# Placing a GELU behind the SiLU of the gate in one ScalarE stop of a Mamba scan kernel

## The chip, the cores and the metric

The kernel runs on one core of a Trainium2 chip. The metric is the device time of one execution, in microseconds (us). The engines are named as in the profile: PE is TensorE (PEld its weight loads), DVE is VectorE, ACT is ScalarE, POOL is GpSimd, SP is SyncE, whose queue issues the DMAs.

## The reference, cut to what matters

One layer adds a Mamba block and a gated feed-forward block to its input, for 4 batches of 512 steps and 512 features.

```python
xn = _layernorm(x, axis=-1)
# Mamba: DI = 1024 channels, N = 16 states per channel, R = 128
proj = einsum('blh,eh->bel', xn, Win);  hs, gate = proj[:, :DI], proj[:, DI:]
hs = _silu(causal_conv(hs, Wconv, 4 taps) + bconv)
dt_in, Bm, Cm = split(einsum('bdl,pd->blp', hs, Wx))
dt = softplus(dt_in @ Wdt.T + bdt);  A = -exp(A_log)
h_t = exp(A * dt_t) * h_(t-1) + dt_t * B_t * hs_t      # for every channel and state
y_t = sum over the 16 states of h_t * C_t
y = (y + hs * D) * _silu(gate)
attn = einsum('bdl,hd->blh', y, Wout)
# feed-forward: HID = 2048, operands rounded to fp8
ffn = qdot(gelu(qdot(xn, w_gating[0])) * qdot(xn, w_gating[1]), w_linear)
out = x + attn + ffn
```

## The kernel before

The program has two parts. `block_a` (the first 242 us) normalises x, projects and convolves it, makes dt and writes to memory what the scan needs. `block_b`, where the change is, does the scan, the gate, the feed-forward and the output projections.

`block_b` runs 32 units in a row: 4 batches b times 8 tiles k of 128 channels. `run_units` writes out the units k = 0 to 3 of the first batch, loops over the middle and writes out the last four. Each engine has its own program, and its order is written by hand; semaphores join the engines. In a unit there are 16 states, n = 0 to 15, and for each one:

- ACT makes `da` = exp(A dt) into one of four PSUM banks (`SLOTS` = 4, line 887). Before state n it waits until DVE has left state n - 4 (`state_left`, line 715): by the scan, if the state is in `POOLED` = (0, 2, 5, 7, 10, 12), and otherwise by the product that follows the scan.
- POOL makes `dbu` (line 928) into one of eight buffers. Three states later it multiplies a POOLED state by C in place (`hp`, line 936), for which it waits for that state's scan.
- DVE scans (line 982). Behind the scan of state n it multiplies state n - 1 by C (`times_c`, line 951), unless that state is one of the POOLED.
- PE transposes and adds the products into `yT` (line 1103), and fits the other matmuls between the states: feed-forward (`ffn`, 1061), gate (1073), output halves (1025) and the linear one (1082). They share two banks, `mm`.

Beside the states ACT makes two stops in which it changes its function table. Before the exp of n = `SWITCH` = 6, in every unit but the first, it copies `y_t` (line 856), makes `sg` = silu of the gate of the unit before (877), and loads the exp table again (878). Before the exp of n = `GELU` = 2, in the units k = 1 to 5, it makes the GELU of the feed-forward tiles of the unit before (867), in place in `gate_bf`, and loads the exp table again (868). These are three tiles of 512 columns (`HIDS`), in the unit k = 5 four.

DVE uses the GELU at n = `GELU_USED` = 4 in the same units: `gate_bf` times `up_bf` (line 997, both bf16), and at n = 5 the clamp to fp8 into `act8` (1002). At n = `GATED` = 7 it multiplies `yT` by `sg` (957). At n = 4 of the units k = 1 to 3 (b > 0) it also adds an output half to `acc` (969), and in the unit k = 5 another one (963).

ACT copies the results of the feed-forward matmuls from PSUM to `gate_bf` and `up_bf` behind the exps from n = `FFN_COPIED` on (line 895): n = 10 to 15 in the units k = 0 to 3, and n = 8 to 15 in the unit k = 4. The first copy of a unit waits for `act8` of the unit before, since it overwrites what DVE reads.

Of the kernel before, what the change touches and what calls it, by code (L numbers as in the profile page):

```python
# [18 lines left out]
ACT = mybir.ActivationFunctionType  # L19
# [25 lines left out]
SLOTS = 4  # L45
WINS = 4
DTS = 4
SWITCH, GATED, GELU = 6, 7, 2
DBUS = 8
POOLED = (0, 2, 5, 7, 10, 12)  # L50
POOL_LAG, PE_LAG = 3, 4
# [10 lines left out]
HIDS = (3, 3, 3, 3, 4)  # L62
FFN_UNITS, MOST = len(HIDS), max(HIDS)
# [5 lines left out]
MADE = {group[:2]: k for k in OUT_A_LIN for group in OUT_A_LIN[k]}  # L69
OUT_A_ADDED = {(5, 4): 0, (5, 15): 1, (6, 4): 2, (7, 4): 3}  # L70
LIN_COPIED = {(5, 15): 0, (6, 12): 1, (6, 15): 2, (7, 13): 3}
GELU_USED = (4, 4, 4, 4, 4)
BACK = 4


# [548 lines left out]
def block_b(nc, xT, win_gate, wout, outT, ident, neg_a, ahead, dram):  # L624
# [10 lines left out]
    with ExitStack() as ctx:  # L635
        def sb(name, shape, dt=F32):
            return ctx.enter_context(nc.sbuf_tensor(name, shape, dt))
# [4 lines left out]
        def sem(name):  # L642
            return ctx.enter_context(nc.semaphore(name))
# [18 lines left out]
        gate_bf = sb("gate_bf", [P, MOST, L], BF16)  # L662
# [25 lines left out]
        ffn_mm, ffn_copied, gelu_ready = sem("ffn_mm"), sem("ffn_copied"), sem("gelu_ready")  # L688
# [8 lines left out]
        def ffn_groups(b, k):  # L697

            return b * (2 * HID // P) + 2 * sum(HIDS[:k])
# [15 lines left out]
        def state_left(u, n):  # L715

            if n in POOLED:
                return scanned, u * N + n + 1
            return prod_ready, u * M + OWN.index(n) + 1

        def unit_loads(b, k):

            return b * (16 * KU // 2) + 16 * (k // 2) + 16

        def run_units(eng, body):

            for k in range(HT):
                body(0, k, True)
            with eng.Fori(0, B - 1) as b:
                for k in range(HT, KU):  # L730
                    body(b, k, False)
                for k in range(HT):
                    body(b + 1, k, False)
            for k in range(HT, KU):
                body(B - 1, k, False)
# [115 lines left out]
        @block.scalar  # L851
        def _(act):
            def sum_of(u, k):

                act.wait_ge(hp_used, u * Y + Y + HPS)
                nc.scalar.activation(y_t[:, :], yT[k % 2][:, :], ACT.Copy).then_inc(y_t_ready, 1)

            def body(b, k, opening):
                u = b * KU + k
                before = (k - 1) % KU  # L860
                first = opening and k == 0
                for n in range(N):
                    if n == GELU and 1 <= k <= FFN_UNITS:

                        act.wait_ge(ffn_copied, ffn_groups(b, k))
                        tiles = gate_bf[:, 0:HIDS[k - 1], :]
                        nc.scalar.activation(tiles, tiles, ACT.Gelu_apprx_tanh).then_inc(gelu_ready, 1)  # L867
                        nc.scalar.preload_act_table_set("natural_log_exp_and_others")  # L868
                    if n == SWITCH and first:
                        nc.scalar.activation(ident_bf[:, :], ident[:, :], ACT.Copy).then_inc(ident_bf_ready, 1)  # L870
                    if n == SWITCH and not first:

                        sum_of(u - 1, before)
                        act.wait_ge(gate_mm, u)
                        if not (opening and k == 1):
                            act.wait_ge(y2_ready, u - 1)
                        nc.scalar.activation(sg[:, :], mm[plan[(before, "gate", 0)][0]][:, :], ACT.Silu).then_inc(sg_ready, 1)
                        nc.scalar.preload_act_table_set("natural_log_exp_and_others")


                    if n == 0:
                        act.wait_ge(unit_loaded[k % 2], unit_loads(b, k))
                    if n >= SLOTS:
                        act.wait_ge(*state_left(u, n - SLOTS))
                    elif not first:
                        act.wait_ge(*state_left(u - 1, n - SLOTS + N))
                    nc.scalar.activation(da[n % SLOTS][:, :], unit[:, k % 2, 0, :], ACT.Exp,  # L887
                                         scale=neg_a[:, k, n:n + 1]).then_inc(da_ready, 1)
                    if k < FFN_UNITS and 0 <= n - FFN_COPIED[k] < 2 * HIDS[k]:

                        at = n - FFN_COPIED[k]
                        if at == 0 and not first:
                            act.wait_ge(act8_ready, b * FFN_UNITS + k)
                        act.wait_ge(ffn_mm, ffn_groups(b, k) + at + 1)
                        nc.scalar.activation((gate_bf, up_bf)[at % 2][:, at // 2, :], mm[plan[(k, "ffn", at)][0]][:, :],  # L895
                                             ACT.Copy).then_inc(ffn_copied, 1)
                    if (k, n) in LIN_COPIED:
                        h = LIN_COPIED[k, n]
                        act.wait_ge(lin_mm, b * HT + h + 1)
                        act.wait_ge(out_b_mm, b * HT + HT)  # L900
                        nc.scalar.activation(ffn_bf[:, h, :], mm[plan[(MADE["lin", h], "lin", h)][0]][:, :], ACT.Copy).then_inc(lin_copied, 1)

            run_units(act, body)

            act.wait_ge(gate_mm, B * KU)
            act.wait_ge(y2_ready, B * KU - 1)
            nc.scalar.activation(sg[:, :], mm[plan[(KU - 1, "gate", 0)][0]][:, :], ACT.Silu).then_inc(sg_ready, 1)
            sum_of(B * KU - 1, KU - 1)
# [32 lines left out]
        def _(dve):  # L941
# [24 lines left out]
            def add_second_half(b, h, bank):  # L966
                dve.wait_ge(out_b_mm, b * HT + h + 1 + HT)
                dve.wait_ge(out_a_added, b * HT + h + 1)
                nc.vector.tensor_tensor(acc[:, h, :], bank[:, :], acc[:, h, :], ALU.add).then_inc(out_b_added, 1)

            def body(b, k, opening):
                u = b * KU + k
                first = opening and k == 0
                for n in range(N):
# [16 lines left out]
                    if k < HT and n == OUT_B_ADDED[k] and not opening:  # L991
                        add_second_half(b - 1, k, mm[plan[(k, "out_b", k)][0]])
                    if 1 <= k <= FFN_UNITS and n == GELU_USED[k - 1]:

                        tiles = gate_bf[:, 0:HIDS[k - 1], :]
                        dve.wait_ge(gelu_ready, b * FFN_UNITS + k)
                        nc.vector.tensor_tensor(tiles, tiles, up_bf[:, 0:HIDS[k - 1], :], ALU.mult).then_inc(act_bf_ready, 1)  # L997
                    if 1 <= k <= FFN_UNITS and n == GELU_USED[k - 1] + 1:

# [195 lines left out]
```

## Time and profile before

| | |
|---|---|
| median of 3 runs | 1196.52 us (1195.93 to 1202.73) |
| the run profiled | 1195.93 us |
| its span in the profile | 1194.1 us |
| first scan / last scan of block_b | 242.6 us / about 1173 us |
| mean granted TensorE clock | 0.906 |

The span runs from the first instruction to the last, and 1.8 us of the run lie around it. In the profile, the busy time of an engine is the union of its instructions; an instruction's row stands under the line of kernel.py. A row of the timeline with xN joins N instructions that follow each other, and what stands in brackets is the idle time ahead of it and who ended it. Instructions of POOL, DVE and ACT that follow without a pause overlap by some 0.1 us, so the distance between two starts is a little under the duration.

### The profile page before, as it was taken

To read this page: it belongs to the slowest core of one execution; us is meant where nothing else is said; L and a number is where in the kernel's file an instruction comes from. 1 tells how busy PE (TensorE), PEld (TensorE's weight loads), DVE (VectorE), ACT (ScalarE), POOL (GpSimd) and SP (SyncE) were. 2 spreads that over 40 slices of the span, in tenths; PEclk is the share of its full clock that TensorE was granted. 3 is DMA by queue.
4 is the path that set the end of the run, shared out by engine and by line. 5 is a ranking of instruction groups with operands and counts; after the bars stand their busy time and mean duration, and the time that the engine had idled before them with its cause. 6 is when DMAs were issued, how large, how long until landed. Compare 5 with 4: busy or idle time off the path is not lost.

```text
span 1194.1 us, 17013 instructions
## 1 busy us (share of the span) xinstructions
PE 939.8 (79%) x4294; PEld 580.9 (49%) x4304; DVE 1070.6 (90%) x1205; ACT 786.1 (66%) x1117; POOL 987.8 (83%) x783
## 2 busy tenths in 40 slices
PE   4979889666777797877686979786879788777888
PEld 3646556234444454544444545444545444444554
DVE  7867878579999999999999999999999999999994
ACT  4888877656777655767675557676746567777551
POOL 5342534499999999999798999998989999999992
PEclk9999999868878899988988998888979899989999
DMA  8566758871111218332112183221202921212100
GB/s 282 205 245 220 276 194 303 335 282 46 56 50 35 80 61 285 126 111 71 55 34 74 44 322 110 82 71 56 80 27 92 321 95 61 69 44 71 37 1 36
DMA packets 53187, 150.53 MB, mean 126 GB/s; under 512 B 5728, under 2 KB 14048, under 8 KB 50016
## 3 DMA queue, kind: packets, MB, share of 16 engines
q1 hardware_dynamic: 53088, 149.41, 35.9%
q8 instruction: 38, 0.62, 0.2%
q14 instruction: 61, 0.50, 0.1%
HBM read 111.37 MB, written 38.01 MB: 125 GB/s over the span
## 4 chain that ended last, share of the span: by engine, by line
POOL 56%; issue 15%; DVE 4%; PE 2%; ACT 1%; POOLq 1%; DVEq 0%
POOL dbu L928 43%; POOL hp L936 13%; DVE gate_bf L997 1%; DVE hp L982 1%; DVE da L982 1%; PE mm L1025 1%; DVE prod L951 1%; PE da L1025 1%; POOLq L927 0%; PE yT L1103 0%; POOLq L933 0%; ACT gate_bf L867 0%; ACT da L887 0%; ACT L868 0%; ACT L867 0%
## 5 line engine op out<-in xcount | busy, mean ns | idle before, releaser
L887 ACT ACTIVATE da<-unit,neg_a 128x512 f32<-128x512 f32 x512 | 341.6, 686 | 306.9 <-DVE prod L951 296.7
L928 POOL TENSOR_TENSOR dbu<-unit,b_head 128x512 f32<-128x512 f32 x384 | 501.3, 1338 | 11.3 <-issue 5.8
L982 DVE TENSOR_TENSOR_SCAN da<-da,dbu 128x512 f32<-128x512 f32 x320 | 383.1, 1218 | 10.8 <-POOL dbu L928 7.8
L1103 PE MATMUL yT<-ident,prod 128*128 128x128 f32 x1280 | 222.2, 302 | 186.0 <-DVE prod L951 184.7
L1103 PEld LDWEIGHTS yT<-ident,prod 128*128 128x128 f32 x1280 | 158.1, 152 | 312.8 <-DVE prod L951 283.8
L982 DVE TENSOR_TENSOR_SCAN hp<-da,dbu 128x512 f32<-128x512 f32 x192 | 231.8, 1207 | 30.3 <-ACT da L887 16.7
L936 POOL TENSOR_TENSOR hp<-hp,c_head 128x512 f32<-128x512 f32 x160 | 205.3, 1283 | 35.6 <-DVE hp L982 35.3
L928 POOL TENSOR_TENSOR dbu<-unit,b_all 128x512 f32<-128x512 f32 x128 | 160.6, 1282 | 0.0
L1061 PE MATMUL mm<-xn_b,w_sb 128*128 128x512 fp8e4 x512 | 145.2, 425 | 6.2 <-ACT gate_bf L895 5.9
L951 DVE TENSOR_TENSOR prod<-da,c_head 128x512 f32<-128x512 f32 x224 | 149.3, 667 | 0.0
L1103 PE MATMUL yT<-ident,hp 128*128 128x128 f32 x768 | 129.3, 296 | 0.0
L1073 PE MATMUL mm<-xnT_b,wgate 128*128 128x512 f32 x256 | 127.5, 598 | 0.3
L1025 PE MATMUL mm<-y,wout_sb 128*128 128x512 f32 x240 | 111.8, 593 | 0.1
L1103 PEld LDWEIGHTS yT<-ident,hp 128*128 128x128 f32 x768 | 102.3, 155 | 0.0
L286 POOL TENSOR_TENSOR hs_lo<-hs,hs_hi 128x512 fp32r<-128x512 f32 x32 | 43.5, 1364 | 69.8 <-ACT hs_hi L465 69.8
L289 POOL TENSOR_TENSOR dt_du<-dt_du,hs 128x512 f32<-128x512 f32 x32 | 41.2, 1287 | 53.8 <-DVE dt_du L405 53.5
L1061 PEld LDWEIGHTS mm<-xn_b,w_sb 128*128 128x128 fp8e4 x512 | 53.7, 109 | 65.7 <-issue 33.2
L350 DVE SCALAR_TENSOR_TENSOR conv<-proj,cols_sb,conv 128x511 f32<-128x511 f32 (+2 forms) x96 | 71.5, 747 | 8.4 <-ACT conv L446 6.0
L1082 PE MATMUL mm<-act,w_sb 128*128 128x512 fp8e4 x256 | 65.2, 389 | 0.0
L951 DVE TENSOR_TENSOR prod<-da,c_all 128x512 f32<-128x512 f32 x96 | 64.4, 672 | 0.0
L520 PE MATMUL proj<-xnT_lo,win_hi 128*128 128x512 f32 x128 | 55.8, 436 | 8.2 <-ACT xnT L427 4.3
L1025 PEld LDWEIGHTS mm<-y,wout_sb 128*128 128x128 f32 x240 | 42.9, 190 | 38.9 <-issue 36.7
(107 smaller groups left out, 1303.0 us busy)
## 6 DMA issues: line engine op xcount, KB each, us to landing
unit<-unit_d SPq DMA_DIRECT2D x32, 768.0 KB, 4.3
unit_d<-dt_du SPq DMA_DIRECT2D x32, 512.0 KB, 2.7
wf<-in_wffn SPq DMA_DIRECT2D x12, 1024.0 KB, 5.9
c_head<-bc_d SPq DMA_DIRECT2D x24, 512.0 KB, 5.7
b_head<-bc_d SPq DMA_DIRECT2D x18, 512.0 KB, 5.5
unit_d<-hsd SPq DMA_DIRECT2D x32, 256.0 KB, 4.3
w_sb<-w_d SPq DMA_DIRECT2D x64, 128.0 KB, 3.4
wgate<-in_win_gate SPq DMA_DIRECT2D x32, 256.0 KB, 2.6
```

What stands on the lines that cost most here:

```text
L350: ins = nc.vector.scalar_tensor_tensor(out=conv[:, k % 2, back:L], in0=proj[k % 3][:, 0:L - back], scalar=cols_sb[:, k, C_TAP + TAPS - 1 - ...
L520: nc.tensor.matmul(bank, hi, low, start=start, stop=False)
L887: nc.scalar.activation(da[n % SLOTS][:, :], unit[:, k % 2, 0, :], ACT.Exp, scale=neg_a[:, k, n:n + 1]).then_inc(da_ready, 1)
L928: nc.gpsimd.tensor_tensor(dbu[:, n % DBUS, :], unit[:, k % 2, 1, :], b_all[n // NS][:, n % NS, :], ALU.mult).then_inc(dbu_ready, 1)
L936: nc.gpsimd.tensor_tensor(hp[:, i % HPS, :], hp[:, i % HPS, :], c_all[m // NS][:, m % NS, :], ALU.mult).then_inc(hp_ready, 1)
L951: nc.vector.tensor_tensor(prod[:, slot, :], da[n % SLOTS][:, :], c_all[n // NS][:, n % NS, :], ALU.mult).then_inc(prod_ready, 1)
L982: nc.vector.tensor_tensor_scan(state, da[n % SLOTS][:, :], dbu[:, n % DBUS, :], 0.0, ALU.mult, ALU.add).then_inc(scanned, 1)
L1025: return nc.tensor.matmul(bank[:, :], wout_sb[:, c, h * P:(h + 1) * P], y2[:, c, :], start=(c == first), stop=(c == KU // 2 - 1))
L1061: ins = nc.tensor.matmul(bank[:, :], wffn[:, k % 2, j, f, s, :].bitcast(FP8), xn8[:, f, :].bitcast(FP8), start=(f == 0), stop=(f == HT - 1))
L1073: ins = nc.tensor.matmul(bank[:, :], wgate[:, k % 2, c * P:(c + 1) * P], xnT[:, c, :], start=(c == 0), stop=(c == 3))
L1082: ins = nc.tensor.matmul(bank[:, :], wlin[:, i, h * P:(h + 1) * P].bitcast(FP8), act8[:, i, :].bitcast(FP8), start=(i == 0), stop=(i == HI ...
L1103: ins = nc.tensor.matmul(yT[k % 2][:, t * P:(t + 1) * P], product[:, t * P:(t + 1) * P], ident[:, :], start=False, stop=last, is_transpose ...
```

## The change

The GELU of the feed-forward leaves its own stop at n = 2. It comes to stand in the stop at n = 6, between the silu of the gate and the load of the exp table. The condition `before < FFN_UNITS` selects the same units, k = 1 to 5. The wait for `ffn_copied` moves with it. DVE takes the GELU at n = 7 in place of n = 4, and so the clamp at n = 8 in place of n = 5; at n = 7 it stands ahead of the gate's product (957).

```diff
-SWITCH, GATED, GELU = 6, 7, 2
+SWITCH, GATED = 6, 7
...
-GELU_USED = (4, 4, 4, 4, 4)
+GELU_USED = (7, 7, 7, 7, 7)
...
                 for n in range(N):
-                    if n == GELU and 1 <= k <= FFN_UNITS:
-
-                        act.wait_ge(ffn_copied, ffn_groups(b, k))
-                        tiles = gate_bf[:, 0:HIDS[k - 1], :]
-                        nc.scalar.activation(tiles, tiles, ACT.Gelu_apprx_tanh).then_inc(gelu_ready, 1)
-                        nc.scalar.preload_act_table_set("natural_log_exp_and_others")
...
                         nc.scalar.activation(sg[:, :], mm[plan[(before, "gate", 0)][0]][:, :], ACT.Silu).then_inc(sg_ready, 1)
+                        if before < FFN_UNITS:
+                            act.wait_ge(ffn_copied, ffn_groups(b, k))
+                            tiles = gate_bf[:, 0:HIDS[before], :]
+                            nc.scalar.activation(tiles, tiles, ACT.Gelu_apprx_tanh).then_inc(gelu_ready, 1)
                         nc.scalar.preload_act_table_set("natural_log_exp_and_others")
```

## Rows read from the trace of the kernel before

**Rows 1.** The page, section 1: the span and each engine's busy time.
```profile
span 1194.1 us, 17013 instructions
PE 939.8 (79%) x4294; PEld 580.9 (49%) x4304; DVE 1070.6 (90%) x1205; ACT 786.1 (66%) x1117; POOL 987.8 (83%) x783
```
**Rows 2.** The page, section 4: the chain that ended last, by engine.
```profile
POOL 56%; issue 15%; DVE 4%; PE 2%; ACT 1%; POOLq 1%; DVEq 0%
```
**Rows 3.** Stretches, busy us: unit k = 2 and unit k = 6 of b = 1.
```profile
531.90:562.00 30.10, 24.07 (x113) 14.63 (x113) 29.01 (x32) 21.28 (x30) 27.88 (x23) 0.89 0.20 67
657.10:682.40 25.30, 23.51 (x127) 14.42 (x125) 25.16 (x30) 14.50 (x21) 24.69 (x21) 1.00 0.10 30
```
**Rows 4.** Waits within block_b (242.6 to 1173.3): us in total, times, longest.
```profile
ACT da L887 <- DVE prod L951: 296.7, 225, 3.8
...
POOL hp L936 <- DVE hp L982: 35.3, 37, 2.9
...
DVE hp L982 <- ACT da L887: 16.7, 15, 1.5
```
**Rows 5.** Groups by line within block_b: count, then busy us and mean ns.
```profile
L997 DVE TENSOR_TENSOR gate_bf<-gate_bf,up_bf 128x1536 bf16<-128x1536 bf16 (+1 forms) x20 | 52.4, 2620 | 0.0
L1002 DVE TENSOR_SCALAR act<-gate_bf 128x1536 fp8e4<-128x1536 bf16 (+1 forms) x20 | 34.1, 1703 | 0.0
```
**Rows 6.** Single lines: shortest, median and longest duration in ns, first and last start.
```profile
L997 DVE TENSOR_TENSOR gate_bf<-gate_bf,up_bf x20: 1090/2334/4711, 277.9 to 1099.6; 128x1536 bf16<-128x1536 bf16 x16, 128x2048 bf16<-128x2048 bf16 x4
...
L1002 DVE TENSOR_SCALAR act<-gate_bf x20: 1534/1662/1929, 284.2 to 1103.5; 128x1536 fp8e4<-128x1536 bf16 x16, 128x2048 fp8e4<-128x2048 bf16 x4
```
**Rows 7.** Timeline of ACT in a unit k = 2: start, us, instruction.
```profile
531.02 1.28 ACT L867 ACT_TABLE_LOAD   x1
532.32 1.49 ACT L867 ACTIVATE gate_bf<-gate_bf 128x1536 bf16<-128x1536 bf16 x1
...
535.12 1.92 ACT L887 ACTIVATE da<-unit,neg_a 128x512 f32<-128x512 f32 x3
...
538.40 0.58 ACT L856 ACTIVATE y_t<-yT 128x512 f32<-128x512 f32 x1
...
542.20 1.30 ACT L887 ACTIVATE da<-unit,neg_a 128x512 f32<-128x512 f32 x2
```
**Rows 8.** Timeline of DVE in the same unit.
```profile
535.93 1.22 DVE L982 TENSOR_TENSOR_SCAN hp<-da,dbu 128x512 f32<-128x512 f32 x1 [1.09 <-ACT da L887]
...
539.90 0.67 DVE L951 TENSOR_TENSOR prod<-da,c_head 128x512 f32<-128x512 f32 x1
540.49 0.68 DVE L969 TENSOR_TENSOR acc<-mm,acc 128x512 f32<-128x512 f32 x1
541.08 2.33 DVE L997 TENSOR_TENSOR gate_bf<-gate_bf,up_bf 128x1536 bf16<-128x1536 bf16 x1
543.34 1.21 DVE L982 TENSOR_TENSOR_SCAN hp<-da,dbu 128x512 f32<-128x512 f32 x1
...
545.05 1.66 DVE L1002 TENSOR_SCALAR act<-gate_bf 128x1536 fp8e4<-128x1536 bf16 x1
```
**Rows 9.** Timeline of POOL in the same unit.
```profile
538.86 3.75 POOL L928 TENSOR_TENSOR dbu<-unit,b_head 128x512 f32<-128x512 f32 x3
544.63 1.27 POOL L936 TENSOR_TENSOR hp<-hp,c_head 128x512 f32<-128x512 f32 x1 [2.02 <-DVE hp L982]
545.86 3.22 POOL L928 TENSOR_TENSOR dbu<-unit,b_head 128x512 f32<-128x512 f32 x2
```
**Rows 10.** Timeline of ACT: first copy of a unit k = 4, GELU of a unit k = 5.
```profile
607.20 0.60 ACT L895 ACTIVATE gate_bf<-mm 128x512 bf16<-128x512 f32 x1 [0.84 <-DVE act L1002]
...
623.22 1.91 ACT L867 ACTIVATE gate_bf<-gate_bf 128x2048 bf16<-128x2048 bf16 x1
```
**Rows 11.** Timeline of DVE, the GELU's product in a unit k = 5.
```profile
631.82 4.48 DVE L997 TENSOR_TENSOR gate_bf<-gate_bf,up_bf 128x2048 bf16<-128x2048 bf16 x1
```
**Rows 12.** Timeline of POOL at the same place.
```profile
631.51 3.70 POOL L928 TENSOR_TENSOR dbu<-unit,b_head 128x512 f32<-128x512 f32 x3
```

## The prediction, made before the changed kernel ran

> **What bounds the kernel now.** I read the page's busy times first. DVE leads with 90% of the span, POOL follows with 83%, and ACT, the engine that the change relieves, has 66% [rows 1]. The chain that ended last names POOL for 56% and ACT for 1% [rows 2]. Neither view says yet what a microsecond on DVE costs. The stretches do: a unit k = 2 lasts 30.1 us with DVE busy for 29.0, and a unit k = 6, which has no GELU, lasts 25.3 us with DVE busy for 25.2 [rows 3]. The units that hold the GELU are the long ones, and DVE fills them. The waits give the direction [rows 4]: ACT waits 296.7 us for DVE's products, so it is early nearly always; POOL's `hp` waits 35.3 us for DVE's scans; DVE waits 16.7 us for ACT, at 15 places of about 1.1 us each. The reader should see that DVE sets the pace in the GELU units, that POOL stands close behind it, and that ACT's idle time is worth nothing. ACT matters by one thing: for how long it is away from its exps at a stretch. It has four banks, so its lead over DVE is a few states at most.
>
> **Part 1: the stop at n = 2 goes.** From its table load to the next exp it takes 535.12 - 531.02 = 4.10 us [rows 7], and DVE's scan behind it came 1.09 us late [rows 8]. That is one of the 15 waits of together 16.7 us [rows 4]. In the other 5 of the 20 GELU units something else made DVE late there. With the stop gone, nothing else at n = 2 is in ACT's way: **-16.7 us**.
>
> **Part 2: the stop at n = 6 grows.** Today it takes 542.20 - 538.40 = 3.80 us from the copy to the exp [rows 7]. To it come the GELU and one table load more, if silu and this GELU need different tables: a load with its step is 532.32 - 531.02 = 1.30 us, so load and GELU are 4.10 - 1.30 = 2.80 us. One of the four loads of a unit is saved, 20 x 1.28 = 25.6 us of ACT [rows 7], but this is time in which ACT would wait for DVE. What counts is when exp 6 comes. It waits for nothing that moves: the stop starts when DVE has left state 1, as now. In the unit shown it would start at 542.20 + 2.80 = 545.00. A scan starts 535.93 - 535.12 = 0.81 us behind the start of its exp, so at 545.81. DVE arrives there early, since GELU product and clamp no longer stand at n = 4 and 5, where they cover the silu stop today. It is free at 541.08, scans state 5 and multiplies state 4 (545.05 - 543.34 = 1.71, of which 0.59 is the product, by 540.49 - 539.90), and is ready at 542.79 [rows 8]. DVE stands still for 3.02 us. The unit has an `acc` addition at n = 4 (540.49 to 541.08), as 9 of the 20 have; the three units k = 1 to 3 of the first batch and the four units k = 4 have none and stand 0.59 us longer, 3.61 us. In the four units k = 5 the addition is there, but the GELU takes 1.91 in place of 1.49 [rows 7, 10]: 3.44 us. Sum: 9 x 3.02 + 7 x 3.61 + 4 x 3.44 = **+66.2 us**. The bounds: with one table for both functions 1.30 us less in each unit, +40; and no less than that, as nothing else can hide the rest: POOL has its `dbu` ready at n = 6, being ahead of DVE there.
>
> A row and a rule differ here. The row shows 1.30 us for a switch, from the load's start to the activation's [rows 7]. The Trainium skill, ScalarE: Activation LUTs, section What ACT_TABLE_LOAD costs, gives 1283 ns for the load, which agrees with the row's 1.28, and adds 1380 ns of drain, 2.66 us in total; by that the grown stop would be 1.36 us longer in each unit and the time some 27 us higher, about 1270. The rows show no such pause ahead of a load.
>
> **Part 3: the GELU's product (L997) moves to n = 7.** Its 20 take 52.4 us, 2.62 each [rows 5], and the single ones lie between 1.09 and 4.71 [rows 6], so they wait for something. In the unit shown it starts at 541.08, POOL's three `dbu` end at 542.61, and it ends at 543.41, 0.80 later [rows 8, 9]: bf16 operations of DVE and POOL's exclude each other, and it got in only when POOL's burst was over. In a unit k = 5 POOL's burst ends at 635.21 and the product at 636.30, 1.09 later for four tiles [rows 11, 12]. The clamp (L1002) shows the other outcome: it starts at 545.05, just behind the restart of POOL at 544.63 (which had waited for scan 5), gets in when that one `hp` ends at 545.90, and ends 0.81 later, and POOL's two `dbu` behind it take 3.22 us, where three take 3.75 without it [rows 8, 9]. Its 20 take 1.70 us each [rows 5], with nothing above 1.93 [rows 6]. After the change the product has the clamp's place: POOL is again idle and waiting (from scan 5 on it has `hp` and two `dbu` to do, 3 x 1.23 = 3.7 us, and DVE needs 0.59 + 3.0 + 2 x 1.12 = 5.8 us to the end of scan 7), restarts at the end of scan 7, and the product follows it by one product of 0.59, as the clamp now does. I give it the clamp's durations, 34.1 us for 20: **-18.3 us**. The bound above: it misses that gap and waits out POOL's burst, which is there `hp` and three `dbu`, 3 x 1.23 + 1.27 = 4.96 from the restart: 4.95 - 0.42 + 0.81 = 5.3 us each, 107 us in place of 34.
>
> **Part 4: the clamp moves to n = 8.** It starts 0.42 + 1.6 (the product) + 0.59 (the gate's product) + 1.12 (scan 8) = 3.7 us behind POOL's restart. POOL's `hp`, pause of 0.8 and three `dbu` have ends at 4.5 and 5.75 us. So it takes 1.6 us if it gets in at the first, 2.9 if at the second. Both outcomes occur: the product at 631.82 went by two such ends between `dbu` [rows 11, 12], and the shortest, 1.09, can have waited 0.3 only [rows 6]. I take the middle, 2.25: 45.0 - 34.1 = **+11 us**, between -2 and +24.
>
> **Part 5: the copy in the unit k = 4.** The first copy, behind exp 8, waits for the clamp, as now [rows 10]; but the clamp then stands at n = 8, and exp 9 is queued behind that copy on ACT. DVE needs it at once: copy 0.6 [rows 10] and exp 1.92 / 3 = 0.64 [rows 7], 1.2 us each: 4 x 1.2 = **+4.9 us**. In the other units the copy follows exp 10, so DVE has exps 9 and 10 in hand and nothing waits. PE's matmuls for the later copies also wait for that copy (two banks): at worst the pause eats all that PE has to spare in a unit, 30.1 - 24.1 = 6 us [rows 3], and the exps between the late copies come that much later, 4 x 6 = +24; I take nothing, as PE's work at that place is less than a unit's. The gate's product moves behind L997 and nobody waits for it soon.
>
> **Sum.** -16.7 + 66.2 - 18.3 + 11 + 4.9 = +47 us. The profiled run is the one of 1195.93 us, 0.6 below the median: 1195.9 + 47.1 = **1243 us**.
>
> **Rivals.** (a) The two functions share a table. No row shows one behind the other. It would take 20 x 1.30 = 26 us off: 1217. (b) The product misses POOL's gap: up to 20 x 3.65 = 73 us more, 1316; with half of them, 1280. Twenty clamps in that place speak against it, that the product reads two tensors for it. (c) PE's late copies hold the exps of the unit k = 4: 1267. (d) On the other side: one load fewer per GELU unit comes back, since ACT's exps set the pace. This decides if ACT's lead at n = 6 is enough to cover 6.6 us. Then 20 x 1.30 come off: 1170. For it speaks that DVE does wait for ACT, 16.7 us; against it the 296.7 us that ACT waits. It is the rule of the Trainium skill, same page, section Table sets: the hidden batching unit: batch activations by set, each switch less is time won. (e) The stop is hidden, since POOL's chain (56%) is the pace: no change, 1196. POOL's 35.3 us of waits for DVE speak against it.
>
> **How the numbers follow.** Forecast 0.66, (a) 0.08, (b) 0.12, (c) 0.06, (d) 0.04, (e) 0.04. The forecast's own range is 1230 to 1256, from part 4's bounds. The range of 8 in 10 runs from (a) to (b) with half: 1216 to 1280; it leaves out (d), (e) and the rest of (b). 1% of this kernel is 12 us, about what a measurement tells from no change. Faster by over 1% is (d), 0.04. Within 1% are (e) and a remnant of (a), 0.06. Slower is the rest, 0.90.
>
> **What would show it.** Right: DVE's waits for ACT's `da` grow from 16.7 to some 65 to 70 us, about 3.0 to 3.6 at n = 6 of each GELU unit; ACT has 20 table loads fewer; L997 takes 1.6 to 1.9 us each; a unit k = 2 lasts 31 to 33 us. Wrong: 40 loads fewer (a); L997 near 5 us (b); ACT copies that wait for PE in the units k = 4 (c); DVE's wait for ACT below 20 us (d or e).

## The result, and the profile after

The changed kernel takes 1241.68 us (median of 4 runs, 1240.76 to 1244.25) against 1197.99 us before (4 runs). The ratio is 1.0363, with a 95% interval of 1.0325 to 1.0399. The profiled run has a span of 1238.5 us, 44.4 more than before.

The page of the changed kernel, section 1, answers to [rows 1]:
```profile
PE 936.5 (76%) x4304; PEld 581.2 (47%) x4304; DVE 1053.9 (85%) x1205; ACT 761.0 (61%) x1097; POOL 995.9 (80%) x783
```
ACT has 20 instructions less, the table loads, and 25 us less to do; DVE has 17 us less to do. Both work less, and the kernel is slower. The loss stands in the waits within `block_b`, which answer to [rows 4]:
```profile
ACT da L885 <- DVE prod L949: 254.8, 190, 5.7
...
ACT gate_bf L893 <- DVE act L1000: 79.4, 16, 7.9
POOL hp L934 <- DVE hp L980: 77.4, 49, 6.3
DVE da L980 <- ACT da L885: 69.5, 29, 3.4
ACT gate_bf L893 <- PE mm L1059: 16.3, 31, 1.4
...
DVE hp L980 <- ACT da L885: 8.9, 5, 3.3
...
DVE acc L961 <- PE mm L1023: 8.4, 4, 2.4
```
Three more rows of the same view of the kernel before, for comparison:
```profile
ACT gate_bf L895 <- DVE act L1002: 3.5, 4, 1.0
DVE acc L963 <- PE mm L1025: 2.9, 4, 0.8
...
DVE da L982 <- ACT da L887: 2.3, 5, 0.8
```
DVE's two rows of waits for ACT come to 78.4 us. Before, the same two came to 16.7 and 2.3, 19.0 us in all. ACT now waits 79.4 us for the clamp ahead of its copies, where before it waited 3.5 us. Its copies also wait longer for PE's matmuls: 16.3 us for those into `gate_bf` and 15.3 for those into `up_bf`, 2.4 and 4.1 before. The groups of DVE's two GELU operations answer to [rows 5], and the single-line view of the product to [rows 6]:
```profile
L995 DVE TENSOR_TENSOR gate_bf<-gate_bf,up_bf 128x1536 bf16<-128x1536 bf16 (+1 forms) x20 | 38.8, 1940 | 0.0
L1000 DVE TENSOR_SCALAR act<-gate_bf 128x1536 fp8e4<-128x1536 bf16 (+1 forms) x20 | 30.6, 1531 | 0.0
```
```profile
L995 DVE TENSOR_TENSOR gate_bf<-gate_bf,up_bf x20: 1654/1669/6124, 283.4 to 1147.3; 128x1536 bf16<-128x1536 bf16 x16, 128x2048 bf16<-128x2048 bf16 x4
```
The product is cheaper than before (38.8 us for 52.4), and all but one of its 20 take 1.65 to 1.94 us.

Now the long stop itself, in a unit k = 2. ACT's timeline answers to [rows 7]:
```profile
549.60 0.58 ACT L856 ACTIVATE y_t<-yT 128x512 f32<-128x512 f32 x1
550.20 1.28 ACT L871 ACT_TABLE_LOAD   x1
551.49 0.60 ACT L871 ACTIVATE sg<-mm 128x512 f32<-128x512 f32 x1
552.11 1.28 ACT L875 ACT_TABLE_LOAD   x1
553.40 1.49 ACT L875 ACTIVATE gate_bf<-gate_bf 128x1536 bf16<-128x1536 bf16 x1
554.91 1.28 ACT L876 ACT_TABLE_LOAD   x1
556.20 2.52 ACT L885 ACTIVATE da<-unit,neg_a 128x512 f32<-128x512 f32 x4
```
The stop lasts 556.20 - 549.60 = 6.60 us, which is the 3.80 of before and 2.80 more. DVE's timeline beside it answers to [rows 8], and POOL's to [rows 9]:
```profile
553.42 0.66 DVE L949 TENSOR_TENSOR prod<-da,c_head 128x512 f32<-128x512 f32 x1
556.93 1.23 DVE L980 TENSOR_TENSOR_SCAN da<-da,dbu 128x512 f32<-128x512 f32 x1 [2.85 <-ACT da L885]
...
559.76 1.67 DVE L995 TENSOR_TENSOR gate_bf<-gate_bf,up_bf 128x1536 bf16<-128x1536 bf16 x1
```
```profile
554.96 1.29 POOL L934 TENSOR_TENSOR hp<-hp,c_head 128x512 f32<-128x512 f32 x1
...
559.34 1.27 POOL L934 TENSOR_TENSOR hp<-hp,c_head 128x512 f32<-128x512 f32 x1 [0.64 <-DVE hp L980]
560.58 1.98 POOL L926 TENSOR_TENSOR dbu<-unit,b_head 128x512 f32<-128x512 f32 x1
```
DVE stands still for 2.85 us at n = 6, then scans states 6 and 7. The end of scan 7 restarts POOL (559.34), which had been idle for 0.64 us only. The product starts 0.42 us behind it and gets in when that `hp` ends (560.61), and POOL's next `dbu` is held for it (1.98 us in place of 1.3).

In the units k = 4 there are two more waits. DVE and ACT there:
```profile
631.41 1.23 DVE L980 TENSOR_TENSOR_SCAN da<-da,dbu 128x512 f32<-128x512 f32 x1 [1.32 <-ACT da L885]
...
637.56 1.22 DVE L980 TENSOR_TENSOR_SCAN hp<-da,dbu 128x512 f32<-128x512 f32 x1 [1.49 <-ACT da L885]
```
```profile
630.20 0.60 ACT L893 ACTIVATE gate_bf<-mm 128x512 bf16<-128x512 f32 x1 [6.58 <-DVE act L1000]
...
636.26 0.60 ACT L893 ACTIVATE up_bf<-mm 128x512 bf16<-128x512 f32 x1 [2.23 <-PE mm L1059]
```
The first is part 5 of the prediction: exp 9 stands behind the copy that waits for the clamp. The second comes later from the same copy. PE's next matmul waited for that copy, ACT's fourth copy waits 2.23 us for PE, and the exp queued behind it is late for scan 12.

### The profile page after: what moved, and what is told of

It is laid out like the page before. It is cut to its first block, busy times and chain, and to the rows that moved or that the text cites. A ratio compares the mean times of both kernels' runs of the same rounds, so it can differ in the third digit from the quotient of the medians.

```text
span 1238.5 us, 17003 instructions
## 1 busy us (share of the span) xinstructions
PE 936.5 (76%) x4304; PEld 581.2 (47%) x4304; DVE 1053.9 (85%) x1205; ACT 761.0 (61%) x1097; POOL 995.9 (80%) x783
## 4 chain that ended last, share of the span: by engine, by line
POOL 53%; issue 17%; DVE 4%; ACT 3%; PE 3%; POOLq 1%; DVEq 0%
POOL dbu L926 41%; POOL hp L934 12%; DVE da L980 1%; DVE gate_bf L995 1%; PE mm L1023 1%; DVE prod L949 1%; DVE hp L980 1%; PE yT L1101 1%; PE da L1023 1%; ACT gate_bf L875 1%; ACT L876 1%; ACT L875 1%; ACT L871 1%; PE mm L1080 0%; POOLq L925 0%
## 5 line engine op out<-in xcount | busy, mean ns | idle before, releaser
L926 POOL TENSOR_TENSOR dbu<-unit,b_head 128x512 f32<-128x512 f32 x384 | 496.0, 1327 | 7.0 <-POOLq L99 3.5
L1101 PE MATMUL yT<-ident,prod 128*128 128x128 f32 x1280 | 214.9, 296 | 127.9 <-DVE prod L949 127.1
L1101 PEld LDWEIGHTS yT<-ident,prod 128*128 128x128 f32 x1280 | 160.8, 150 | 242.1 <-DVE prod L949 186.4
L1059 PE MATMUL mm<-xn_b,w_sb 128*128 128x512 fp8e4 x512 | 166.7, 475 | 92.9 <-ACT gate_bf L893 92.9
L926 POOL TENSOR_TENSOR dbu<-unit,b_all 128x512 f32<-128x512 f32 x128 | 175.2, 1398 | 0.0
L1059 PEld LDWEIGHTS mm<-xn_b,w_sb 128*128 128x128 fp8e4 x512 | 59.4, 118 | 165.2 <-issue 142.9
L1101 PE MATMUL yT<-ident,hp 128*128 128x128 f32 x768 | 124.9, 289 | 0.0
L1101 PEld LDWEIGHTS yT<-ident,hp 128*128 128x128 f32 x768 | 98.2, 150 | 0.0
L893 ACT ACTIVATE gate_bf<-mm 128x512 bf16<-128x512 f32 x64 | 38.1, 595 | 96.4 <-DVE act L1000 79.4
L1080 PE MATMUL mm<-act,w_sb 128*128 128x512 fp8e4 x256 | 70.9, 414 | 15.4 <-DVE act L1000 15.4
```

The lines of the kernel that those rows point to most:

```text
L926: nc.gpsimd.tensor_tensor(dbu[:, n % DBUS, :], unit[:, k % 2, 1, :], b_all[n // NS][:, n % NS, :], ALU.mult).then_inc(dbu_ready, 1)
L1059: ins = nc.tensor.matmul(bank[:, :], wffn[:, k % 2, j, f, s, :].bitcast(FP8), xn8[:, f, :].bitcast(FP8), start=(f == 0), stop=(f == HT - 1))
L1080: ins = nc.tensor.matmul(bank[:, :], wlin[:, i, h * P:(h + 1) * P].bitcast(FP8), act8[:, i, :].bitcast(FP8), start=(i == 0), stop=(i == HI ...
L1101: ins = nc.tensor.matmul(yT[k % 2][:, t * P:(t + 1) * P], product[:, t * P:(t + 1) * P], ident[:, :], start=False, stop=last, is_transpose ...
```

## The experiments

The runs of the kernel before beside these experiments had medians of 1198.9 to 1200.0 us.

**The use alone, late.** The kernel before with one line changed, so that ACT keeps both stops.
```diff
-GELU_USED = (4, 4, 4, 4, 4)
+GELU_USED = (7, 7, 7, 7, 7)
```


> The kernel before, with DVE's use of the GELU alone moved, from n = 4 and 5 to n = 7 and 8; ACT keeps both stops. My theory: the loss of the change comes from the long stop of ACT, so most of it is not here. What is: the silu stop at n = 6 is no longer covered (0.2 us in 13 units, 0.8 in 7: 8 us), the copy in the units k = 4 waits for the clamp (5 to 10 us), the product meets POOL in the middle of its work, so its 20 may be cheaper or dearer by 20 us. 1200 to 1225 us, most likely 1213. Rival theory: the late place of DVE's use is what costs, not the stop; then 1235 to 1245 us, as the whole change.

Measured: 1253.2 us, ratio 1.048 (1.0422 to 1.0537). Both theories miss: it is slower than the whole change. The product takes 38.1 us more than before (90.5 for 52.4), the clamp 9.7 less, and DVE's waits for ACT grow by 16.6 us to 35.6; these three come to 45 of the 54 us. The product's group, then the timelines of DVE and POOL in a unit k = 2:
```profile
L997 DVE TENSOR_TENSOR gate_bf<-gate_bf,up_bf 128x1536 bf16<-128x1536 bf16 (+1 forms) x20 | 90.5, 4525 | 0.0
```
```profile
567.18 6.22 DVE L997 TENSOR_TENSOR gate_bf<-gate_bf,up_bf 128x1536 bf16<-128x1536 bf16 x1
```
```profile
565.18 2.53 POOL L928 TENSOR_TENSOR dbu<-unit,b_head 128x512 f32<-128x512 f32 x2
567.63 1.29 POOL L936 TENSOR_TENSOR hp<-hp,c_head 128x512 f32<-128x512 f32 x1
568.86 1.30 POOL L928 TENSOR_TENSOR dbu<-unit,b_head 128x512 f32<-128x512 f32 x1
570.08 2.51 POOL L928 TENSOR_TENSOR dbu<-unit,b_all 128x512 f32<-128x512 f32 x2
```
Without the long wait at n = 6, POOL is not idle when scan 7 ends. It goes from one burst (instructions without a pause between them) into the next, and the product, which starts at 567.18, waits until 572.59 and ends 0.81 later. So do 12 of the 20; the other 8 get in at the first end of a POOL instruction. That is rival (b) of the prediction: it would have been the outcome of the late use, had the long stop not emptied POOL's queue first. So the two halves of the change are not separable: the stop costs DVE its time at n = 6 and pays for the product's gap.

**One load more in the stop.**
```diff
                         if before < FFN_UNITS:
+                            nc.scalar.preload_act_table_set("natural_log_exp_and_others")
                             act.wait_ge(ffn_copied, ffn_groups(b, k))
```


> The changed kernel, with one more table load between silu and GELU, so that the stop is longer by one switch in each of 20 units and nothing else differs. My theory (each microsecond of the stop stands on DVE's path, and a switch costs the 1.30 us of the row): 1242 + 20 x 1.30 = 1268 us, and DVE's waits for ACT 78 + 26 = 104 us. By the figure of the Trainium skill for a switch (ScalarE: Activation LUTs, What ACT_TABLE_LOAD costs: 2.66 us) it would be 1295. Rival theory (the stop is partly hidden): under 1260.

Measured: 1257.1 us, ratio 1.0475 (1.0451 to 1.0499). DVE's waits for ACT:
```profile
DVE da L981 <- ACT da L886: 95.5, 29, 4.7
...
DVE hp L981 <- ACT da L886: 8.4, 6, 3.1
```
They come to 103.9 us, as expected: each load more adds (103.9 - 78.4) / 20 = 1.28 us to DVE's wait. The total grew by 15.4 only, not 26 (by 17.2 between the two profiled spans), so the time lies where the rival had put it, and the waits where the theory had. The product takes 34.3 us here (38.8 in the changed kernel, whose first product meets POOL and takes 6.12), and DVE's wait for PE at the `acc` addition at the end of the units k = 5 falls from 8.4 to 3.5 us. 25.5 - 4.5 - 4.9 = 16.1. That PE catches up in the longer pause would explain the second; no run tests it. The Trainium skill's 2.66 us for a switch (ScalarE: Activation LUTs, What ACT_TABLE_LOAD costs) is not what this run shows; the load's own 1283 ns there agree.

**One load less in the stop.**
```diff
                         sum_of(u - 1, before)
+                        if before < FFN_UNITS:
+                            nc.scalar.preload_act_table_set("gelu_apprx_tanh_and_others")
...
-                        nc.scalar.activation(sg[:, :], ..., ACT.Silu).then_inc(sg_ready, 1)
+                        nc.scalar.activation(sg[:, :], ..., ACT.Tanh).then_inc(sg_ready, 1)
```


> The changed kernel, with tanh in place of silu for the gate, loaded in the units k = 1 to 5 from the table that also holds the GELU, so that the stop has two loads in place of three (the gate's function is another one, and the output with it). My theory: 1242 - 26 = 1216 us, DVE's waits for ACT 78 - 26 = 52 us. It is the price that my rival (a) stood for. Rival theory (the number of loads does not matter, the place of the stop does): 1238 to 1245 us.

Measured: 1262.8 us, ratio 1.053 (1.0497 to 1.0563): a shorter stop, and 21 us more. Waits for ACT, and the product's group:
```profile
DVE da L982 <- ACT da L887: 40.4, 29, 2.0
...
DVE hp L982 <- ACT da L887: 6.2, 5, 3.1
```
```profile
L997 DVE TENSOR_TENSOR gate_bf<-gate_bf,up_bf 128x1536 bf16<-128x1536 bf16 (+1 forms) x20 | 97.0, 4852 | 0.0
```
The waits fell by 31.8 us, to 46.6. The product grew by 58.2, and the clamp fell by 7.3. With a wait of 1.4 us at n = 6 in place of 2.85 (unit k = 2), POOL is still in its burst when scan 7 ends, so this is the first experiment's collision again, in 14 of the 20 units.

**The stop at n = 2 alone, away.** The GELU itself is left out.
```diff
                         tiles = gate_bf[:, 0:HIDS[k - 1], :]
-                        nc.scalar.activation(tiles, tiles, ACT.Gelu_apprx_tanh).then_inc(gelu_ready, 1)
-                        nc.scalar.preload_act_table_set("natural_log_exp_and_others")
+                        act.sem_inc(gelu_ready, 1)
```


> The kernel before without the GELU and its two table loads at n = 2 (the GELU itself is left out, DVE multiplies the raw gate tiles at n = 4 as before). It measures part 1 of the prediction by itself. My theory: 1198 - 17 = 1181 us, give or take 8 for the product, whose meeting with POOL shifts; DVE waits for ACT 2 to 5 us. Rival theories: ACT's time counts in full, 20 x 4.1 = 82 us less (1116); or POOL sets the pace and nothing comes off (1198).

Measured: 1194.5 us, ratio 0.9966 (0.9941 to 0.9991). Waits for ACT and the product's group:
```profile
DVE da L981 <- ACT da L886: 2.2, 5, 0.8
```
```profile
L996 DVE TENSOR_TENSOR gate_bf<-gate_bf,up_bf 128x1536 bf16<-128x1536 bf16 (+1 forms) x20 | 66.7, 3335 | 0.0
```
Part 1's 16.7 us are there (19.0 became 2.2), but the product takes 14.3 us more. Where DVE now comes to it 1 us earlier within a burst of POOL whose end stays, it only waits longer (3.51 us in place of 2.33 in a unit k = 2). Only 4 us are left.

**Another instruction for the product.** In three of the four runs so far, the product's meeting with POOL decides. The next runs ask what makes the two exclude each other.
```diff
-                        nc.vector.tensor_tensor(tiles, tiles, up_bf[:, 0:HIDS[k - 1], :], ALU.mult).then_inc(act_bf_ready, 1)
+                        nc.vector.scalar_tensor_tensor(out=tiles, in0=tiles, scalar=1.0, in1=up_bf[:, 0:HIDS[k - 1], :],
+                                                       op0=ALU.mult, op1=ALU.mult).then_inc(act_bf_ready, 1)
```


> The kernel before, with the GELU's product written as a scalar_tensor_tensor (gate x 1.0 x up), the same numbers in another instruction. Theory now: the tensor_tensor on bf16 excludes POOL's two-input operations and waits until they leave it a gap, up to POOL's whole burst; the other form runs at one element per cycle and waits for nothing: 1.66 us for three tiles and 2.2 for four, whatever POOL does, 35 us for 20 in place of 52: 1199 - 17 = 1182 us, and POOL's operations beside it at their usual 1.23 apart. Rival theory: the bf16 product is slow for another reason (its place, a shared bank with POOL), and either form takes 2.6 us: 1199.

Measured: 1217.3 us, ratio 1.0144 (1.0124 to 1.0163), 17 us slower where 17 faster were expected. One product on DVE's timeline, and POOL beside it:
```profile
548.73 3.11 DVE L997 SCALAR_TENSOR_TENSOR gate_bf<-gate_bf,up_bf 128x1536 bf16<-128x1536 bf16 x1
```
```profile
546.51 3.72 POOL L928 TENSOR_TENSOR dbu<-unit,b_head 128x512 f32<-128x512 f32 x3
```
POOL's burst ends at 550.23, and the product ends 1.61 us later. This form runs at half the speed (1.61 us for 0.81) and waits just the same; its 20 take 73.8 us. My theory that the fast bf16 form is what excludes POOL falls.

The same edit was made in the first experiment (use late) and in the one with a load less, before this result was known.

> The first experiment (DVE's use at n = 7 and 8, both stops of ACT kept; 1253 us) with the product as scalar_tensor_tensor. Theory: all that the late use costs is the product's wait for POOL (90.5 us for 20), what else moves is the 8 us at n = 6 and the copy of the units k = 4: 1253 - 55 + 8 (a clamp that meets POOL again) = 1206 us. Rival theory: the late place costs by itself (the copies and PE's matmuls behind them): 1240 us or more.

Measured: 1265.3 us (single runs from 1255.5 to 1282.8), ratio 1.0537 (1.0449 to 1.0626).

> The changed kernel with tanh for silu and two loads in the stop (1263 us), with the product as scalar_tensor_tensor; the gate's function is another one. Theory: the shorter stop did give back 32 us of DVE's waits for ACT, and the product lost 58 by meeting POOL; with the product out of the way the first is seen alone: 1242 - 32 = 1210 us. Rival theory: the shorter stop itself makes it slower: 1240 us or more.

Measured: 1280.5 us, ratio 1.0684 (1.0655 to 1.0714). Both theories miss for the same reason: their 20 products take 97.6 and 113.1 us. Both times lie where the rival theories put them (1240 us or more), but they don't speak for those, since the product was not out of POOL's way as the experiments meant it to be.

**The gate's order turned, product and clamp at n = 5, slow form.**
```diff
-GELU_USED = (7, 7, 7, 7, 7)
+GELU_USED = (5, 5, 5, 5, 5)
...
                         sum_of(u - 1, before)
+                        if before < FFN_UNITS:
+                            act.wait_ge(ffn_copied, ffn_groups(b, k))
+                            tiles = gate_bf[:, 0:HIDS[before], :]
+                            nc.scalar.activation(tiles, tiles, ACT.Gelu_apprx_tanh).then_inc(gelu_ready, 1)
                         act.wait_ge(gate_mm, u)
...
-                    if 1 <= k <= FFN_UNITS and n == GELU_USED[k - 1] + 1:
+                    if 1 <= k <= FFN_UNITS and n == GELU_USED[k - 1]:
```
The GELU leaves its place behind the silu; the product is the scalar_tensor_tensor.

> A version that should beat both: one stop at n = 6, GELU ahead of silu, DVE's product and clamp both at n = 5, so that they fall into the time in which DVE waits for exp 6; product as scalar_tensor_tensor. Theory: of the 3.0 to 3.6 us at n = 6 product (1.66) and clamp (1.5 to 2.7) take the place, no wait at n = 2, no wait at n = 9 in the units k = 4: 1242 - 20 x 1.66 - 20 x 1.4 - 10 = 1171 us, 1165 to 1185. Rival theory (the stop's length costs wherever DVE's use stands): 1225 us or more.

Measured: 1239.7 us, ratio 1.0327 (1.0305 to 1.0349). DVE waits for ACT at n = 6 no more: the largest of its rows of waits for ACT comes to 2.3 us. But the products take 91.3 and 30.2 us by shape, 121.5 in all, the most of any run. So the time is the rival's (1225 us or more) and its reason, a wait for the long stop, is not there.

**One input of the product in PSUM.** The kernel with a load less (1262.8 us), tensor_tensor into bf16 again, with the second factor read from the PSUM bank of state 6, which holds other numbers than `up_bf`. The product is cut into tiles of 512 columns and stands one place earlier, ahead of the product of state 6.
```diff
+                        dve.wait_ge(scanned, u * N + n)
+                        for j in range(HIDS[k - 1]):
+                            ins = nc.vector.tensor_tensor(gate_bf[:, j, :], gate_bf[:, j, :], da[(n - 1) % SLOTS][:, :], ALU.mult)
+                        ins.then_inc(act_bf_ready, 1)
                     if n > 0 and n - 1 in OWN:
                         times_c(b, k, n - 1)
...
-                        nc.vector.tensor_tensor(tiles, tiles, up_bf[:, 0:HIDS[k - 1], :], ALU.mult).then_inc(act_bf_ready, 1)
```


> The changed kernel with tanh for silu and two loads in the stop (1263 us), with the GELU's product reading its second factor from PSUM (the bank of state 6, one tile of 512 at a time, in place of up_bf, so the feed-forward's numbers are others), one place earlier, ahead of the product of state 6. Theory now: a DVE operation waits for POOL's two-input operations if it needs a second read of SBUF, in whatever form; with one input in PSUM it doesn't. The product then takes 3 x 0.6 = 1.9 us beside a busy POOL (97 us for 20 become 40), the clamp some 8 us more, and the shorter stop is seen alone: 1263 - 57 + 8 = 1214 us. Rival theory (bf16 on DVE is excluded by POOL wherever its inputs lie, or the shorter stop costs by itself): 1250 us or more.

Measured: 1228.2 us, ratio 1.0257 (1.0212 to 1.0301). Groups of product and clamp, then DVE and POOL in one unit:
```profile
L1003 DVE TENSOR_SCALAR act<-gate_bf 128x1536 fp8e4<-128x1536 bf16 (+1 forms) x20 | 48.7, 2436 | 0.0
L989 DVE TENSOR_TENSOR gate_bf<-gate_bf,da 128x512 bf16<-128x512 bf16 x64 | 39.5, 675 | 0.0
```
```profile
585.45 1.86 DVE L989 TENSOR_TENSOR gate_bf<-gate_bf,da 128x512 bf16<-128x512 bf16 x3
...
589.56 2.53 DVE L1003 TENSOR_SCALAR act<-gate_bf 128x1536 fp8e4<-128x1536 bf16 x1
```
```profile
586.33 1.26 POOL L936 TENSOR_TENSOR hp<-hp,c_head 128x512 f32<-128x512 f32 x1
587.55 1.28 POOL L928 TENSOR_TENSOR dbu<-unit,b_head 128x512 f32<-128x512 f32 x1
588.78 2.49 POOL L928 TENSOR_TENSOR dbu<-unit,b_all 128x512 f32<-128x512 f32 x2
```
The product runs through POOL's whole burst and neither is held: three tiles in 1.86 us, POOL at its usual pace. The 20 products cost 39.5 us in place of 97.0. But the clamp behind it, which has a single input, in SBUF, now meets the burst and waits for its end (591.27, and ends 0.82 later): 48.7 us in place of 23.3. So 57.5 - 25.4 = 32 of the 49 us that I expected came off, and the run came down by 34.6.

**A gap for the product in POOL's program.** The kernel before, with one wait more on POOL.
```diff
+                    if 1 <= k <= FFN_UNITS and n == 8:
+                        pool.wait_ge(act_bf_ready, b * FFN_UNITS + k)
                     nc.gpsimd.tensor_tensor(dbu[:, n % DBUS, :], ...).then_inc(dbu_ready, 1)
```


> The kernel before with one wait more: in the units k = 1 to 5 POOL waits ahead of its dbu of n = 8 until the GELU's product (n = 4) is done, so that its burst of hp and three dbu has a gap where the product stands. Theory: the product waits for the dbu in flight at most, 1.0 to 1.3 us each in place of 2.6 (52 us become 24), POOL loses 1 us a unit of the 2 that it waits anyway: 1200 - 28 = 1172 us, 1168 to 1185. Rival theory (POOL sets the pace too, and gives back what DVE gains): 1195 us or more.

Measured: 1178.8 us, ratio 0.984 (0.9799 to 0.9882). The product, then POOL's waits:
```profile
L999 DVE TENSOR_TENSOR gate_bf<-gate_bf,up_bf 128x1536 bf16<-128x1536 bf16 (+1 forms) x20 | 34.6, 1732 | 0.0
```
```profile
POOL dbu L930 <- DVE gate_bf L999: 17.5, 18, 1.2
POOL hp L938 <- DVE hp L984: 11.9, 28, 2.0
```
The product falls by 17.8 us, to 34.6 where I had expected 24, and the run by 20.2. POOL's new wait of 17.5 us is paid with the 23.4 us that it no longer waits for DVE's scans (35.3 before).

**The one stop, GELU first, with such a gap.** The kernel of the turned order with the tensor_tensor product, and on POOL `pool.wait_ge(act8_ready, b * FFN_UNITS + k)` ahead of the `dbu` of n = 9.

> The one stop at n = 6 with the GELU ahead of the silu, DVE's product and clamp both at n = 5, and POOL waits ahead of its dbu of n = 9 until the clamp is done. Theory: product and clamp take 0.8 to 1.6 and 1 us, in the time in which DVE waits for exp 6 (3.0 to 3.6 us); no wait at n = 2, none at n = 9 of the units k = 4. What stays at n = 6 is under 1 us: 1200 - 17 + 16 - 21 - 14 = 1164 us, 1155 to 1180. Rival theory (the long stop costs its length wherever DVE's use stands): 1225 us or more.

Measured: 1182.0 us, ratio 0.9865 (0.9824 to 0.9906). DVE waits no more for ACT at n = 6, but the product still takes 60.4 us: the wait stands behind a `dbu` and an `hp` that the product meets. In the last run it stands one state earlier, at n = 8.

> The version before it (one stop, GELU first, product and clamp at n = 5; 1182 us), with POOL's wait for the clamp one state earlier, ahead of the dbu of n = 8, so that neither that dbu nor the hp behind it stands before the product. Theory: the product's 20 fall from 60 us to some 22 (0.95 each), and of the 2 us per unit so won about half comes back as a wait for exp 6, since the long stop (6.6 us) is then what ends last: 1182 - 20 x 0.8 = 1166 us, 1160 to 1177, DVE's waits for ACT 20 to 35 us. Rival theory (POOL, held for longer, gets behind and DVE waits for its dbu): 1180 us or more.

Measured: 1174.4 us, ratio 0.9789 (0.9759 to 0.9818), the fastest of all. DVE's waits, and the product:
```profile
DVE da L982 <- POOL dbu L928: 23.9, 53, 0.8
DVE hp L982 <- POOL dbu L928: 10.3, 13, 6.2
...
DVE da L982 <- ACT da L885: 6.5, 10, 1.0
```
```profile
L997 DVE TENSOR_TENSOR gate_bf<-gate_bf,up_bf 128x1536 bf16<-128x1536 bf16 (+1 forms) x20 | 33.7, 1686 | 0.0
```
The time is in the range expected, the account is not. The product takes 33.7 us, not 22. DVE's waits for ACT stay under 8 us; what comes back is a wait for POOL's `dbu`, 53 short ones of together 23.9 us (7.8 before), so the rival has a part in it. With DVE's work laid into the stop, and POOL held off while that work runs, the merged order is 2.1% faster than the kernel before, so one long stop need not cost anything. But most of the 2.1% is the gap in POOL's program: with it, the kernel with two stops is 1.6% faster already (1178.8 us). The merged kernel is another 4 us below that, but the two intervals overlap and the gap stands at another place, so no run shows what the merging itself is worth.

## Why the prediction was right, and where it was not

The time (1243 forecast, 1242 measured) came out closer than its parts, two of which miss by 14 and 11 us in opposite directions. The direction and the main term follow from the mechanism; that the time fits to 2 us is luck.

- **What bounds the kernel.** Right: ACT and DVE both have less to do, and the time rises by what DVE waits for ACT.
- **Part 1** (-16.7): right as DVE's wait, shown by the run without that stop. That run also shows what the step left out: with the use at n = 4, 14 of the 17 us go back to the product.
- **Part 2** (+66.2): right. The stop is 6.60 us, and DVE's wait at n = 6 is 2.84 or 2.85 us in the nine units k = 1 to 3 with an addition, 3.44 in those without, save for 2.94 in the very first, and 3.0 to 3.3 in k = 5, by DVE's timeline 62 us in all. In 18 of the 20 units it is 0.17 to 0.18 under the forecast, in the first and the last by more. The run with a load more shows DVE's wait growing one for one: 1.28 us for a load of 1.28.
- **Part 3** (-18.3): near in its size, -13.6, as 19 of 20 products meet the gap; the missing 4.5 us are the very first product, which meets a POOL without pause and takes 6.12. Wrong in its cause. "bf16 operations of DVE and POOL's exclude each other" does not hold: the product with a PSUM input ran beside POOL in bf16, and the slower form with both inputs in SBUF waited as before. And the forecast had no word on how narrow the gap is: with 1.3 us less of stop it is gone in 14 of the 20 units. The forecast's own figures gave POOL 2.1 us of idle time there (5.8 against 3.7). It had 0.64, since the burst ahead of `hp` 5 ran on until 554.96, and scan 5 had ended 1.46 us before.
- **Part 4** (+11): failed. The clamp costs 30.6 us, 3.5 less than before, not 11 more. At n = 8 it gets in at the first end of a POOL instruction in 19 of 20 cases (1.50 to 1.51 us for three tiles), and the very first meets no POOL instruction at all (0.94 us). The forecast had given this outcome half of the chances. That it can lose is shown by the run with the PSUM input, where it takes 2.4.
- **Part 5** (+4.9): too small. The first wait is there (1.25 to 1.32 us in the four units k = 4), but the second, through PE's matmul and ACT's copy, adds 1.2 to 1.5 us in each: 10.8 us in all for the two. At the end of the units k = 5, DVE's wait for PE at the `acc` addition grows from 2.9 to 8.4 us; that this comes from the same lateness of PE is likely, but no run isolates it. The forecast took nothing for both. Rival (c) had the mechanism in the units k = 4, with a bound of 24 us; 5.6 us of it came true, and the 5.5 us in the units k = 5 stood in no part.
- **The sum**: 62 - 16.7 + 10.8 - 13.6 - 3.5 + 5.5 = 44.5 us, against 44.4 of the spans. Smaller moves are not in it, so the fit is no proof of each term.
- **The signs.** DVE's waits for ACT came to 78.4 us, not 65 to 70: the second wait of the units k = 4 adds 5.6 of it. The sign of rival (c), ACT copies that wait for PE in these units, appeared beside the signs of the forecast.
- **Rivals.** (a) fell: there are 20 loads less, not 40. That it would have been faster is not so: the run with two loads in the stop took 1262.8 us, 46 us over its forecast price of 1217, since (a) and (b) are tied: without the third load the product loses its gap. (b) happened to one product of the 20 here. Its price was set somewhat low: 5.3 us each, where 5.8 to 8.0 were measured in the run with the late use alone and the one with a load less. (d) and (e) fell: the time rose, and DVE's wait for ACT with it.

## What to carry to other kernels

An engine with slack (here ACT, which waits 297 us for DVE) is cheap by its total but not by its longest stop: two stops that the buffers cover can cost less than one that they don't, though merging saves a table load. Where another engine's work depends on gaps in a third one's program, moving it by a microsecond can cost more than the edit's own terms; price it by where it lands in that program, and if it matters, make the gap with a semaphore rather than by chance.

## What the runs showed of the hardware

A DVE operation with both tensor inputs in SBUF waits while POOL runs two-input operations back to back, for POOL's whole burst if it must. It does so in the tensor_tensor form (ends 0.81 us behind POOL's end for three bf16 tiles) and in the scalar_tensor_tensor form (1.61 us behind it). With one of its inputs in PSUM, and cut into tiles of 512 columns, it ran through the burst in 1.86 us for three tiles, and POOL kept its pace. The clamp, with a single SBUF input, is held too (ends 0.82 us behind the burst). The Trainium skill, VectorE: DVE Perf Modes, section Two Vector instructions with no wait between them, says that the second SBUF read interface is shared with GpSimd, and that DVE uses it for the second of two SBUF inputs, or for the only one in a two-port mode. The three runs agree with it, for the clamp if it runs in such a mode; its 0.94 us for three tiles with POOL idle, half of what the product from PSUM takes, fit that.

At which end of a POOL instruction DVE gets in follows a pattern. In the profiles of all these kernels, 434 products and clamps with SBUF inputs alone start while POOL is in a burst: 282 get in at the first end (for 33 of them it was the burst's end as well), 152 at the end of the whole burst, later on, and none at an end between. Where POOL had just restarted from a pause of over 0.1 us, so that its first instruction was running, DVE got in at the end of that one in all 97 cases. In the middle of a burst both outcomes occur, and what decides between them stays open.
